# A transformer block's FFN input transposed through DRAM and VectorE instead of TensorE

## The edit

For chunks 0 to 9 (`YT1` is 10) the dequantized tile is stored to DRAM, loaded back with the 32x32 squares at their transposed places, and transposed within the squares by VectorE into the same PSUM bank that TensorE wrote. TensorE's `tx` remains for chunks 10 to 15. The FFN products come later in TensorE's order, the work of ScalarE and VectorE is reordered to suit, the transfers of the loop are reordered, and the two halves of a batch's FFN weights are loaded at different places.

```diff
+    YT1 = NCH - BLAG - 1
+    y_dram = nc.dram_tensor("ffn_tokens", (YT1, TT, P, D), f32, kind="Internal").ap()
+    y_ld_v = y_dram.rearrange("b t (a p) (m g f) -> b t g p m a f", p=BLK, g=P // BLK, f=BLK)
...
+            def store_y(b, t):
+                sp.wait_ge(xd_ok, TT * b + t + 1)
+                sp.dma_start(y_dram[b, t], h2[:, t, :]).then_inc(y_st[t], 16)
+
+            def load_y(b, t):
+                sp.wait_ge(y_st[t], 16 * (b + 1))
+                for g_ in range(P // BLK):
+                    sp.dma_start(h2[g_ * BLK:(g_ + 1) * BLK, t, :].rearrange("p (m a f) -> p m a f", m=KB, f=BLK),
+                                 y_ld_v[b, t, g_]).then_inc(y_ld[t], 16)
...
             for j in range(BLAG, NCH):
                 store(b - 1, 3)
+                if b % CB == 0 and b > 0:
+                    load_wd(b // CB, 0)
                 load_xb(b, 2)
                 load_xb(b, 3)
                 spill(j)
-                if b % CB == 0 and b > 0:
-                    load_wd(b // CB)
+                if j + 1 < NCH:
+                    store_xn(j + 1)
+                    store_y(b, 0)
                 load_xb(b + 1, 0)
...
                 load_xb(b + 1, 1)
-                store_xn(j + 1)
-                load_xt(j + 1, 0)
-                load_xt(j + 1, 1)
-                load_xa(j + 2)
+                if j + 1 < NCH:
+                    load_y(b, 0)
+                    load_xt(j + 1, 0)
+                    load_xt(j + 1, 1)
+                    if b % CB == 0 and b > 0:
+                        load_wd(b // CB, 1)
+                    store_y(b, 1)
+                    load_xa(j + 2)
+                    load_y(b, 1)
+                    store_y(b, 2)
...
                 if j + 1 < NCH:
+                    load_y(b, 2)
+                    store_y(b, 3)
                     store(b, 0)
+                    load_y(b, 3)
+                    load_xt(j + 1, 2)
+                    load_xt(j + 1, 3)
                     store(b, 1)
...
-                load_xt(j + 1, 2)
-                load_xt(j + 1, 3)
                 if j + 1 < NCH:
                     store(b, 2)
                 load_hq(q + 1)
...
             def tx(b, t):
-                if not is_chunk(b):
+                if not YT1 <= b < NCH:
                     return
...
                 vv(j, 1)
                 if j + 1 < NCH:
-                    tx(b, 0)
                     qq(q, 1)
-                    tx(b, 1)
                     kk(j, 2)
+                    vv(j, 2)
+                    qq(q, 2)
                     ffn(b, 0)
-                    tx(b, 2)
-                    vv(j, 2)
+                    kk(j, 3)
+                    qq(q, 3)
                     ffn(b, 1)
-                    qq(q, 2)
-                    tx(b, 3)
                     ffn(b, 2)
-                    qq(q, 3)
-                    kk(j, 3)
+                    vv(j, 3)
                     ffn(b, 3)
-                    vv(j, 3)
...
+            def yt(b, t):
+                if t == 0:
+                    dve.wait_ge(c_ok, b // CB + 1)
+                dve.wait_ge(y_ld[t], 64 * (b + 1))
+                if tx_bank(b, t) is tx_ps:
+                    when(dve, xlo_ok, TT * b + t - (t == 2))
+                else:
+                    dve.wait_ge(hlo_ok, KB * (b + BLAG) + 3)
+                nc.vector.transpose(tx_bank(b, t)[:, :], h2[:, t, :]).then_inc(xt_done, 1)
```

More of the change, by code:

```diff
@@ L175, in adaln_block @@
         xn_st, tt_ok, nmr_ok = map(sem, ("xn_st", "tt_ok", "nmr_ok"))
+        y_st = [sem(f"y_st{i}") for i in range(TT)]
+        y_ld = [sem(f"y_ld{i}") for i in range(TT)]
         xt_ld = [sem(f"xt_ld{i}") for i in range(2)]
@@ L227, in tx_bank @@
         def tx_bank(b, t):
-            return ta_ps[0] if t == 1 and b < NCH - BLAG - 1 else tx_ps
+            return ta_ps[0] if t == 1 and b < YT1 else tx_ps
         def by_matmul(b):
@@ L331, in store_wd, with load_wd @@
                 sp.dma_start(wd_dram[n, 1], wd_lo[:, :, :].rearrange(flat).bitcast(f32)).then_inc(wd_st, 16)
-            def load_wd(n):
+            def load_wd(n, part):
                 sp.wait_ge(f_done, TT * CB * n)
                 sp.wait_ge(wd_st, 32 * (NB - 1))
-                sp.dma_start(wd_hi[:, :, :].rearrange(flat).bitcast(f32), wd_dram[n, 0]).then_inc(wd_ld, 16)
-                sp.dma_start(wd_lo[:, :, :].rearrange(flat).bitcast(f32), wd_dram[n, 1]).then_inc(wd_ld, 16)
+                sp.dma_start((wd_hi, wd_lo)[part][:, :, :].rearrange(flat).bitcast(f32), wd_dram[n, part]).then_inc(wd_ld, 16)
             def load_wmod(m):
@@ L433, in _ @@
                 if b - 1 == NCH - CB:
-                    load_wd(NB - 1)
+                    load_wd(NB - 1, 0)
+                    load_wd(NB - 1, 1)
                 load_xb(b, 2)
@@ L564, in tx @@
                 pe.wait_ge(xd_ok, TT * b + t + 1)
[L565 to L568, removed]
+                pe.wait_ge(xlo_ok, TT * b + t)
                 for kb in range(KB):
-                    last = pe.transpose(tx_bank(b, t)[:, kb * P:(kb + 1) * P], h2t(b, t)[:, kb * P:(kb + 1) * P], ident[:, :])
+                    last = pe.transpose(tx_ps[:, kb * P:(kb + 1) * P], h2t(b, t)[:, kb * P:(kb + 1) * P], ident[:, :])
                 last.then_inc(xt_done, 1)
@@ L1133, in _ @@
                 centre(b, 3)
+                squares(b, 3)
+                exp_q(q, 1)
                 xd_high(b, 0)
-                squares(b, 3)
-                xd_high(b, 1)
-                exp_q(q, 1)
+                delta_high(q, 0)
                 exp_k(j, 2)
-                delta_high(q, 0)
-                xd_high(b, 2)
                 delta_high(q, 1)
@@ L1144, in _ @@
                         weight_high(ended, kb)
+                xd_high(b, 1)
                 exp_q(q, 2)
+                xd_high(b, 2)
+                delta_high(q, 2)
+                exp_k(j, 3)
+                exp_q(q, 3)
                 xd_high(b, 3)
-                delta_high(q, 2)
-                exp_q(q, 3)
                 delta_high(q, 3)
-                exp_k(j, 3)
                 nc.scalar.preload_act_table_set(GELU_SET)
@@ L2035, in _ @@
                 q_amax(b, 2)
-                xd_low(b, 0)
                 q_scale(b, 2)
@@ L2040, in _ @@
                 q_grid(b, 2)
+                yt(b, 0)
                 q_adaln(b, 3)
+                minus_x(q, 0)
                 q_amax(b, 3)
+                xd_low(b, 0)
                 q_scale(b, 3)
-                xd_low(b, 1)
[L2045 to L2055, removed]
+                q_of(q, 1)
+                q_recip(b, 3)
+                minus_x(q, 1)
+                q_grid(b, 3)
+                k_of(j, 2)
+                newton_a(q, 0)
+                v_of(j, 2)
+                newton_b(q, 0)
+                yt(b, 1)
+                newton_a(q, 1)
+                xd_low(b, 1)
                 newton_b(q, 1)
[L2057 to L2060, removed]
                 q_of(q, 2)
                 minus_x(q, 2)
+                yt(b, 2)
+                final(b, 0)
                 if ended is not None:
@@ L2065, in _ @@
                     weight_low(ended, 1)
-                xd_low(b, 3)
-                final(b, 2)
+                xd_low(b, 2)
                 newton_a(q, 2)
                 newton_b(q, 2)
+                k_of(j, 3)
+                xt(j + 1, 0)
+                xt(j + 1, 1)
+                q_of(q, 3)
+                minus_x(q, 3)
+                yt(b, 3)
+                final(b, 1)
                 if ended is not None:
                     weight_low(ended, 2)
-                q_of(q, 3)
-                minus_x(q, 3)
+                xd_low(b, 3)
+                newton_a(q, 3)
+                newton_b(q, 3)
                 if ended is not None:
                     weight_low(ended, 3)
-                newton_a(q, 3)
-                newton_b(q, 3)
-                k_of(j, 3)
+                final(b, 2)
+                v_of(j, 3)
                 final(b, 3)
-                v_of(j, 3)
             h_low(15, 0)
```

## The computation

```python
h = _layernorm(x) * (1 + ca) + sa
Q, K, value = elu(h@Wq+bq)+1, elu(h@Wk+bk)+1, h@Wv+bv
KV, Ksum = sum_s(K * value), sum_s(K)
V = Q * KV / (Q * Ksum + 1e-6)
x = x + ga * gelu(V @ Wo + bo)
h = _layernorm(x) * (1 + cb) + sb
xd = dequantized(fp6_e2m3_blocks_of_32(h))      # and wd likewise
x = x + gb * (xd @ wd.T + bias)
```

## Where the time went without the edit

| what | before |
|---|---|
| median of three runs | 987.18 us (986.03 to 987.44) |
| the profiled execution: its own time, its span | 988.7 us, 986.9 us |
| TensorE busy | 958.7 us (97%) |
| VectorE busy | 814.5 us (83%) |
| ScalarE busy | 659.0 us (67%) |
| GpSimd busy | 417.5 us (42%) |
| one 128x512 transposition in 32x32 squares on VectorE (median) | 0.72 us |
| granted TensorE clock, mean | 0.998 |
| data moved, packets | 171.89 MB, 146520 (97784 under 512 B) |

### One profiled run, no edit

How to read it: one execution, slowest core, us unless ns; L and a number is a source line. 1 busy time by engine, 2 the same in 40 slices (tenths; PEclk the granted TensorE clock), 3 DMA queues, 4 the chain that set the end, 5 groups by cost and what they waited for, 6 DMA issues and landing times.

```text
span 986.9 us, 13548 instructions
## 1 busy us (share of the span) xinstructions
PE 958.7 (97%) x4348; PEld 775.4 (79%) x4348; DVE 814.5 (83%) x1605; ACT 659.0 (67%) x1090; POOL 417.5 (42%) x378
## 2 busy tenths in 40 slices
PE   6989998999999999999999999999999998999998
PEld 2758786788888888888888888888888787787787
DVE  5799769897878789887878879887888868899886
ACT  3444557766958577685857578685756766977961
POOL 0080322462808255270816446081634542642342
PEclk9999999999999999999999999999999999999999
DMA  8647657755554646584473555576445134274212
GB/s 304 261 171 258 231 217 209 281 139 152 186 186 171 166 154 199 172 290 140 176 196 131 159 206 180 160 272 188 140 123 197 50 118 131 71 250 139 54 54 86
DMA packets 146520, 171.89 MB, mean 174 GB/s; under 512 B 97784, under 2 KB 97784, under 8 KB 136720
## 3 DMA queue, kind: packets, MB, share of 16 engines
q1 hardware_dynamic: 146448, 171.01, 52.7%
HBM read 102.78 MB, written 68.20 MB: 173 GB/s over the span
## 4 chain that ended last, share of the span: by engine, by line
PE 76%; DVE 8%; ACT 7%; DMA 3%; issue 3%; POOL 1%; SPq 1%; DVEq 0%; ACTq 0%; POOLq 0%
PE kvq_ps L465 42%; PE o_ps L465 25%; PE ta_ps L465 3%; PE tx_ps L570 2%; DMA ffn_columns<-wd_lo 2%; PE o_ps L603 1%; ACT xr L913 1%; DVE hu_lo L1643 1%; ACT xr L916 1%; DMA wof<-wmod 1%; DVE hu_lo L1576 1%; PE ta_ps L481 1%; DVE xa L1558 1%; DVE xr L1635 1%; DVE xr L1618 1%
## 5 line engine op out<-in xcount | busy, mean ns | idle before, releaser
L465 PE MATMUL kvq_ps<-hu_hi,w_hi 128*128 128x512 f32 x512 | 202.9, 396 | 5.4 <-DVE ek L1595 2.8
L465 PE MATMUL kvq_ps<-hu_lo,w_hi 128*128 128x512 f32 x512 | 199.7, 390 | 0.0
L465 PE MATMUL kvq_ps<-hu_hi,w_lo 128*128 128x512 f32 x512 | 199.4, 389 | 0.0
L1352 POOL TENSOR_TENSOR g<-g,rows 128x512 f32<-128x512 f32 x44 | 57.4, 1316 | 265.3 <-ACT g L967 265.3
L465 PEld LDWEIGHTS kvq_ps<-hu_hi,w_hi 128*128 128x128 f32 x512 | 96.1, 188 | 26.6 <-DVE ek L1595 4.1
L465 PEld LDWEIGHTS kvq_ps<-hu_lo,w_hi 128*128 128x128 f32 x512 | 96.1, 188 | 20.5
L465 PEld LDWEIGHTS kvq_ps<-hu_hi,w_lo 128*128 128x128 f32 x512 | 96.3, 188 | 19.1
L465 PE MATMUL kvq_ps<-hq_hi,w_hi 128*128 128x512 f32 x256 | 101.4, 396 | 1.3 <-DVE xr L1618 1.1
L1367 POOL TENSOR_TENSOR h<-y,s 128x512 f32<-128x512 fp8e4 x56 | 72.7, 1298 | 68.3 <-DVE y L1732 68.3
L465 PE MATMUL kvq_ps<-hq_lo,w_hi 128*128 128x512 f32 x256 | 99.9, 390 | 0.0
L465 PE MATMUL kvq_ps<-hq_hi,w_lo 128*128 128x512 f32 x256 | 99.7, 389 | 0.0
(11 more groups left out here) (282 smaller groups left out, 2351.5 us busy)
## 6 DMA issues: line engine op xcount, KB each, us to landing
xa<-x SPq DMA_DIRECT2D x16, 1024.0 KB, 5.7
h_spill<-hu_hi SPq DMA_DIRECT2D x16, 1024.0 KB, 5.2
h_spill<-hu_lo SPq DMA_DIRECT2D x16, 1024.0 KB, 7.5
hq_hi<-h_spill SPq DMA_DIRECT2D x16, 1024.0 KB, 6.1
hq_lo<-h_spill SPq DMA_DIRECT2D x16, 1024.0 KB, 8.2
misc<-x SPq DMA_DIRECT2D x64, 256.0 KB, 2.9
out<-g SPq DMA_DIRECT2D x48, 256.0 KB, 2.3
xn_tokens<-xa SPq DMA_DIRECT2D x11, 1024.0 KB, 5.3
```

Of the source, the lines that this page charges most:

```text
L465: last = pe.matmul(psum, a, b, start=start and m == 0, stop=stop and m == len(parts) - 1)
L1352: nc.gpsimd.tensor_tensor(gt(b)[:, t, :], gt(b)[:, t, :], rows[:, GA, :], ALU.mult).then_inc(gg_ok, 1)
```

## Timing with the edit

The edit cost 3.0% of the run time.

The changed kernel takes 1016.01 us (median of four runs, 1015.0 to 1021.53) against 987.21 us for the kernel before (median of four runs): 1.0299 times the time before, 95% interval 1.0272 to 1.0326. The profiled execution took 1015.0 us, its span is 1013.2 us.

What follows compares the result with a forecast made beforehand. The prediction took TensorE to bound the main loop, so work leaving its queue shortens it. It summed 987.2 - 16 (transposes removed) + 3.5 (waits) to 974.5 us, range 968.5 to 988.

Steps and rivals of the forecast that it cites:

- TensorE bounds the loop before the change, without idle time: Main loop, 462.4 to 518.6 us: TensorE has no idle time at full clock; VectorE works 46.28 of 56.20 us.
- 40 groups of transposes cost 14 to 18 us of TensorE's queue: TensorE's queue, chunks 0 to 9: each group costs 0.36 to 0.45 us, all on the path that sets the end.
- VectorE comes to 90% of a chunk, still less than TensorE: VectorE, each chunk: 2.9 us more makes about 49.2 of some 54.6 us, with less room to catch up.
- FFN's products, moved later, leave time for the tile: TensorE's order: FFN's four tiles move several products later, 2.7 us each, which should cover a tile's trip.
- A tile's trip takes 5 to 6 us: DMA queue: a 256 KB store (2.3 us) and a four-piece load (2.3 us each, issued together), with waits.
- The weights' second half is least covered: Next batch's FFN weights, twice in the loop: second half issued about half a chunk later, 11.1 us to land.
- On the other side, late tiles cost 3.5 us in every chunk, 1006 us: In-order queue: late last tiles lose 35 us over ten chunks against 16 gained; slower by over 0.2%: 0.17.
- The sum: Whole kernel: 987.2 - 16 + 3.5 gives 974.5 us; faster by over 0.2%: chance 0.77.
- term of 3.5 us for waits: Least covered transfers, the weights' second half and the fourth tile: 3 to 4 us taken off for waits.

## Looking back

### Why the prediction was wrong

The forecast was 974.5 us, faster by 1.3%; the kernel became slower by 3.0%, 1016.0 us. The main cause: TensorE now waits for VectorE, 30.0 us in ten chunks ahead of query products. The queries have one PSUM bank, and VectorE must drain it (read a finished product out, `q_of`) before TensorE can write the next. VectorE's transposition was put into the one in-order queue that also holds this drain, at a place where that queue had almost no gap (21.3 us of the loss), and TensorE's new order asks for the drain some 6.5 us earlier. The runs make a ladder, each step one more part of the change; the trip is the tile's store to DRAM and load back:

| kernel | us | step |
|---|---|---|
| before (measured again beside the runs) | 987.5 | |
| TensorE's transposes of ten chunks left out, old orders | 976.2 | -11.3 |
| the new orders, VectorE's transposition cut to 32 columns, no trip | 983.4 | +7.2 |
| VectorE's transposition whole | 1004.7 | +21.3 |
| the trip through DRAM: the change | 1016.0 | +11.3 |

The steps depend on each other. With the query drains moved ahead of tile work, VectorE's transposition costs 16.6 us (975.9 to 992.5) and the trip 24.7 (992.5 to 1017.2), and that move gains 12.2 us without the trip and nothing with it. No single part explains the 28.5 us between the table's first and last row; VectorE's transposition is the largest in the kernel's own order.

Point by point:

- *TensorE bounds the loop before the change, without idle time.* Right: before, an ordinary chunk is 56.4 us and TensorE has no idle time in it.
- *40 groups of transposes cost 14 to 18 us of TensorE's queue.* Right as queue time: where nothing waits, an ordinary chunk runs at 54.7 us, 1.7 us less. But it was taken as a gain of the path, and in the old orders only 11.3 us came out, as TensorE then ran into VectorE's drains: a chunk took about 55.3 us.
- *VectorE comes to 90% of a chunk, still less than TensorE.* This step failed: VectorE was taken to keep up because its share of a whole chunk was below TensorE's. The share was a mean over a stretch with two halves. Between 478.8 and 498.6 us VectorE was already busy for 18.61 of 19.80 us before the change, and 14.60 of 20.39 in the next 20 us.

```profile
478.80:498.60 19.80, 19.80 (x95) 16.36 (x94) 18.61 (x43) 17.56 (x32) 15.76 (x14) 1.00 0.57 153
498.60:518.99 20.39, 20.39 (x93) 16.82 (x92) 14.60 (x24) 10.51 (x16) 1.28 (x2) 1.00 0.64 203
```

  In these rows (the windows view before) the third busy time is VectorE's. The transposition of the first tile went into the full half, ahead of the drain. In the changed kernel that drain begins 5.0 us after its operand is ready (443.99 to 448.95), before the change 2.5 us (265.91 to 268.42), and the product behind it waits 2.1 us in each of ten chunks; with the transposition cut to 32 columns it waits 0.95 us.
- *FFN's products, moved later, leave time for the tile.* This step failed too, as it looked at what moved later and not at what thereby moved earlier. The third query product came 39.6 us into a chunk, 5.4 us after its one PSUM bank was drained; with FFN's first two products behind it TensorE is free for it at 33.1 us, 2.1 us before the drain ends.
- *A tile's trip takes 5 to 6 us.* This size was wrong: the trip was taken as two landing times. From GpSimd's end to the landing of the last piece it takes 13.8 us for the second tile of an ordinary chunk and 17.3 us where a batch's weights stand beside it. Issuing a load's four pieces takes 2.6 us of the queue, and a tile's store stands behind the pieces of earlier loads. But the cover was larger too: with the trip left out, VectorE comes to that tile only 13.5 us after it is ready. VectorE waits for these loads 17.5 us in total, 3.7 us at most, and the trip costs 11.3 us in the kernel's own order.
- *The weights' second half is least covered.* In the changed kernel FFN's first product does not wait for it; in the two chunks that load it TensorE waits 2.17 and 3.25 us for a drain that stands behind a late tile. With the drains moved ahead, the wait that was forecast came, though the half took some 6 us to land and not 11.1: FFN's first product waited 1.5 and 1.9 us in these two chunks, and started as the half landed (at 458.32 for an issue at 452.34, at 698.28 for one at 692.13).
- *On the other side, late tiles cost 3.5 us in every chunk, 1006 us.* The side was right and near in time, the mechanism was only a part of it: without any trip the kernel is still at 1004.7 us.
- *The sum.* 987.2 - 16 + 3.5 is 974.7 and not 974.5. Its term of 3.5 us for waits failed in size: the waits ahead of query products alone are 30.0 us, and the lower clock behind six of them comes on top.

Why half a microsecond on VectorE per tile is worth so much: two things add to it, both seen without the trip when the transposition is cut from 512 to 32 columns. First, in the chunk that ends the first batch the transposition takes 0.71 us whole and 0.21 cut, and the two VectorE instructions behind it become shorter as well: the norm's `q_adaln` takes 0.70 us instead of 1.12, and `minus_x` (a step of the attention's denominator) 1.27 instead of 1.51. GpSimd works beside them in both runs, at other moments; that this makes the difference was not tested. Together they bring the drain some 1.17 us sooner, and TensorE's gap falls from 2.1 to 0.95 us. Second, the gap of 2.1 us is followed in six of ten chunks by some 3 us at half the clock: an ordinary chunk with such a fall takes 58.7 us and one without it 57.4. With the transposition cut, none of the gaps of 0.95 us is followed by a fall, and an ordinary chunk takes 56.0 us.

### What to carry to other kernels

When work moves to an engine with room to spare on average, look at that engine's timeline at the very place where the work goes, and at the next result that another engine waits for behind it. When products are moved later in a fixed order, list what thereby moves earlier, and hold each against the time at which its bank is drained. A trip through DRAM costs its issue time and its place in the queue, not only its landing time; hold it against the time at which the engine that takes the tile would come to it anyway.

### What the runs showed of the hardware

- The clock: in the changed kernel TensorE did nothing in the 2.1 us before 449.74. Behind this gap its granted clock is 0.62 over 3.26 us, and within them the pitch is 0.43 us, that of 1.2 GHz instead of 2.4 (windows view of the changed kernel). The same kind of gap is followed by such a fall in six of ten chunks and not in the other four:

```profile
449.74:453.00 3.26, 3.26 (x9) 2.64 (x10) 3.06 (x7) 2.35 (x4) 2.12 (x2) 0.62 1.01 391
```

  The Trainium skill, "TensorE: Matmul & The Clock Gate", section "Wait — 56ns, not 53.3ns?", gives 426.7 ns from start to start for 512 columns at the lower level; this trace agrees (450.56 to 450.99).
- A load of 64 KB in runs of 128 bytes took the queue 0.64 us to issue (median of 160 in the changed kernel, 0.56 to 2.25); four of them took some 2.6 us, about as long as one took to land (median 2.6 us).
- VectorE's `minus_x` took 1.51 us at 446.24 in the changed kernel, while GpSimd added a row from 445.72 to 447.46, and 0.44 us at 449.77, when GpSimd was idle. It stood ahead of the drain in the old order too, and took 0.84 us there (at 267.66, with GpSimd's addition ending at 268.22). The Trainium skill, "SBUF — State Buffer", section "Who interferes with whom", says that a VectorE `tensor_scalar` in a two-port mode and a GpSimd instruction block one another for a whole instruction. This trace agrees: `minus_x` ended 0.29 us after GpSimd's instruction, and 0.28 us after it in the kernel before. No run here moved `minus_x` by itself.
